# A graph network on one core: the copy-out of the first convolution's tiles in two instructions, deeper rings, moved loads, respaced steps

## The chip, the cores and the metric

The kernel runs on one core of a Trainium2 chip. The metric is the time of one execution on the device in microseconds (us). Lower is better. The profile is of one execution and names the engines PE (TensorE, matmuls), DVE (VectorE), ACT (ScalarE), POOL (GpSimd) and SP (SyncE, which issues DMAs).

## What is computed

A graph of 6250 nodes with 128 features has 106250 edges, sorted by destination node. Two layers follow one another. The first is a pair of graph convolutions, the second a message layer over the edges:

```
h = relu(layernorm(x))
def gcn(x, W, b):
    h = x @ W                                  # self-loops are added to the edges
    dinv = rsqrt(degree)
    msgs = h[s] * (dinv[s] * dinv[d])
    return segment_sum(msgs, d) + b
x = x + gcn(relu(gcn(h, W1, b1)), W2, b2)
h = relu(layernorm(x))
msg = relu(concat(h[src], edge_attr) @ W_msg + b_msg)
u = concat(h, segment_mean(msg, dst)) @ W_upd + b_upd
x = x + relu(layernorm(u) * gamma + beta + h)
```

## The kernel before

Edges are taken in 104 supertiles of 1024, each of eight tiles of 128. The two graph convolutions need, for each destination, the sum over its edges of rows of the source table. Of each eight supertiles five are summed "densely" and three by gathering.

**Dense.** The 40 tiles of five supertiles make up one strip: a matrix `[source within block, 50 source blocks (49 and one for padding), 320 destinations]`, which counts edges. Edges of a tile lie in a window of 12 destinations. For each tile, `tile` on DVE makes one-hot rows (`lo_oh`, `key_oh`, and `carry_oh` for the tile before). `build` on PE multiplies them into a window of 600 counts in PSUM, in two banks of 300 (25 source blocks times 12 destinations each). ACT copies the window into the strip at the tile's destination offset (L848). There are two windows in PSUM, used in turn. `apply` on PE then multiplies the node table, in three bf16 parts, with the strip: 49 blocks times 3 matmuls of 320 columns.

**Gathered.** POOL issues eight indirect DMAs (L616) per supertile. DVE makes one-hots (`one_hot_gather`), PE multiplies (`aggregate`, L1173), and DVE adds the result into `acc` (`add_gather`, L1638).

The first convolution runs in 13 periods q = 0 to 12 of 40 steps t. In a period PE builds strip q and at the same time applies strip q - 1, and ACT, DVE and PE each walk the same steps in their own program order. A fourteenth turn applies the last strip. From q = 3 on, a unit of work on finished nodes (`second_z`, `second_relu`, `second_mm`, `second_part0`, `second_rest`, `second_part1`, `second_part2`, `second_own`) is woven in. It passes from DVE to ACT to PE to ACT to DVE to ACT to DVE to PE. A step waits for the one before it, and whatever follows a waiting step on its engine waits with it. Each strip, 4 MB, is stored to memory when its period ends, and the second convolution (L616 and L1156 again, with strips loaded) follows. The message layer (L645, L1288, L1308) comes last, and the change leaves it alone.

The rings set how far DVE may run ahead of PE:

```python
KR, LR = 4, 5                       # slots for key_oh and carry_oh, and for lo_oh
if T >= KR:
    dve.wait_ge(s_built, T - KR + 1)
```

## Time and profile before

| What | us |
|---|---|
| Median of three runs | 2385.19 (2381.02 to 2386.4) |
| The profiled execution, its own time | 2386.69 |
| Its span in the trace | 2384.8 |
| PE busy | 1749.3 (73%) |
| POOL busy | 1396.0 (59%) |
| DVE busy | 1132.2 (47%) |
| ACT busy | 834.4 (35%) |

Busy time is the time in which the engine has an instruction in work. The shares are averages over stages that have different limits, so what a change in one stage is worth has to be read in that stage. The first convolution's periods lie between 223.9 and about 835 us of the span.

### The profile page before, as it was taken

How to read it: one execution, taken by the hardware profiler on the slowest of the kernel's cores; microseconds unless marked ns; L12 is line 12 of the kernel's file. 1: busy time of each engine (PE TensorE's matmuls, PEld its weight loads, DVE VectorE, ACT ScalarE, POOL GpSimd, SP SyncE). 2: the span in 40 equal slices, each digit the busy share in tenths (PEclk: the TensorE clock that was granted, in tenths of full speed). 3: DMA queues.
4: the chain of work that ended last, by engine and by line, in shares of the span. 5: the costliest groups of instructions: out<-in, count | busy, mean ns of one | idle time of the engine just before them, and what ended most of it. 6: DMA issues, size and time to landing. Idle time of an engine off the chain costs nothing.

```text
span 2384.8 us, 42825 instructions
## 1 busy us (share of the span) xinstructions
PE 1749.3 (73%) x13649; PEld 1448.2 (61%) x13649; DVE 1132.2 (47%) x4217; ACT 834.4 (35%) x1724; POOL 1396.0 (59%) x1477
## 2 busy tenths in 40 slices
PE   2995888888888847888887476666766576667674
PEld 2994556565556635666665466665666576557664
DVE  3846766776777611333333233443343434433443
ACT  1647666666666610111110122222222222222222
POOL 0001754445535207777774677777777777777775
PEclk9986898999899978899998687777777777777776
DMA  3003454334534384777773853343433344333441
GB/s 80 1 0 103 147 181 149 131 131 149 189 124 136 112 304 157 243 261 261 260 262 103 244 151 106 110 110 101 115 110 106 105 109 114 109 102 106 110 110 46
DMA packets 237230, 330.71 MB, mean 139 GB/s; under 512 B 27842, under 2 KB 202417, under 8 KB 233697
## 3 DMA queue, kind: packets, MB, share of 16 engines
q1 hardware_dynamic: 172260, 208.45, 26.1%
q0 software_dynamic: 56576, 115.96, 17.9%
q10 hardware_dynamic: 8188, 3.92, 0.7%
q8 instruction: 84, 1.38, 0.2%
q14 instruction: 122, 0.99, 0.1%
HBM read 249.28 MB, written 78.95 MB: 138 GB/s over the span
## 4 chain that ended last, share of the span: by engine, by line
POOL 34%; PE 28%; issue 18%; DMA 6%; DVE 6%; ACT 4%; DVEq 2%; ACTq 0%; SPq 0%; POOLq 0%
POOL gbuf L645 26%; PE banks L1156 11%; POOL gbuf L616 8%; PE banks L1145 5%; DMA gbuf<-table,idx_ring 4%; PE banks L989 3%; ACT arena L848 2%; PE banks L1173 2%; DMA arena<-in_src 1%; DVEq L1633 1%; PE banks L1288 1%; PE banks L1149 1%; PE banks L1013 1%; PE banks L1308 1%; DVE unit L1543 0%
## 5 line engine op out<-in xcount | busy, mean ns | idle before, releaser
L616 POOL DMA_INDIRECT gbuf<-table,idx_ring x624 | 599.9, 961 | 678.2 <-ACT idx_ring L823 406.9
L645 POOL DMA_INDIRECT gbuf<-table,idx_ring x832 | 790.6, 950 | 293.1 <-issue 246.9
L1156 PE MATMUL banks<-arena 128*128 128x320 bf16 x3822 | 637.7, 310 | 7.5 <-issue 5.1
L848 ACT ACTIVATE arena<-banks 128x600 f32 x520 | 376.5, 724 | 209.0 <-PE banks L1149 139.8
L1156 PEld LDWEIGHTS banks<-arena 128*128 128x128 bf16 x3822 | 348.7, 100 | 131.4 <-issue 7.8
L1288 PE MATMUL banks<-oh,gbuf 128*128 128x75 f32 x1664 | 264.0, 316 | 219.9 <-ACT gbuf L939 219.3
L1288 PEld LDWEIGHTS banks<-oh,gbuf 128*128 128x128 f32 x1664 | 247.9, 231 | 230.9 <-issue 230.9
L1308 PE MATMUL banks<-w_edge,arena 128*128 128x128 f32 x1664 | 287.3, 343 | 103.7 <-ACT arena L929 103.4
L1795 DVE TENSOR_TENSOR gbuf<-banks,gbuf 128x512 f32<-128x512 f32 x208 | 141.4, 690 | 446.2 <-DMA gbuf<-table,idx_ring 411.3
L1308 PEld LDWEIGHTS banks<-w_edge,arena 128*128 128x128 f32 x1664 | 266.5, 252 | 131.9 <-issue 94.4
L1145 PE MATMUL banks<-key_oh,lo_oh 128*128 128x300 bf16 x1040 | 238.1, 316 | 94.6 <-DVE carry_oh L1619 74.6
L939 ACT ACTIVATE gbuf<-gbuf 128x512 f32<-128x512 f32 x208 | 128.8, 629 | 357.4 <-DVE gbuf L1795 357.4
L929 ACT ACTIVATE arena<-banks 128x512 f32<-128x512 f32 x208 | 118.5, 596 | 321.9 <-PE banks L1298 277.8
L1616 DVE TENSOR_SCALAR key_oh<-iota_key,hi_key 128x600 bf16<-128x600 f16 x520 | 196.9, 379 | 0.0
L1759 DVE TENSOR_SCALAR oh<-iota_w,rel_col 128x75 f32<-128x75 f32 x832 | 174.8, 283 | 36.7 <-issue 36.2
L1145 PEld LDWEIGHTS banks<-key_oh,lo_oh 128*128 128x128 bf16 x1040 | 87.7, 102 | 163.7 <-DVE carry_oh L1619 108.7
L1615 DVE TENSOR_SCALAR lo_oh<-iota_key,lo_key 128x128 bf16<-128x128 f16 x520 | 138.9, 267 | 92.7 <-PE banks L1149 47.5
L1298 PE MATMUL banks<-ident,arena 128*128 128x128 f32 x832 | 159.4, 357 | 22.8 <-DMA arena<-in_edge_attr 20.5
L1298 PEld LDWEIGHTS banks<-ident,arena 128*128 128x128 f32 x832 | 140.8, 197 | 23.9 <-DMA arena<-in_edge_attr 13.4
L1149 PEld LDWEIGHTS banks<-carry_oh,lo_oh 128*128 128x128 bf16 x1014 | 107.3, 106 | 42.8
L1629 DVE TENSOR_SCALAR oh<-iota_w,rel_col 128x75 bf16<-128x75 f32 x624 | 130.1, 281 | 2.5 <-ACT acc L794 0.9
L1619 DVE TENSOR_SCALAR carry_oh<-iota_carry,carry_key 128x50 bf16<-128x50 f16 x507 | 127.6, 252 | 0.0
(193 smaller groups left out, 1425.3 us busy)
## 6 DMA issues: line engine op xcount, KB each, us to landing
arena<-in_edge_attr SPq DMA_DIRECT2D x104, 512.0 KB
strips_dram<-arena SPq DMA_DIRECT2D x13, 4000.0 KB
arena<-strips_dram SPq DMA_DIRECT2D x13, 4000.0 KB, 14.1
gbuf<-table,idx_ring POOLq DMA_INDIRECT x1456, 2.6
table<-arena SPq DMA_DIRECT2D x12, 384.0 KB, 4.5
table<-split_buf SPq DMA_DIRECT2D x12, 384.0 KB, 2.7
arena<-table SPq DMA_DIRECT2D x12, 384.0 KB, 5.8
dinv_bc<-dinv_dram SPq DMA_DIRECT2D x12, 256.0 KB, 8.1
```

Source lines behind the costliest of these rows:

```text
L616: pool.indirect_dma_start(out=G_split[:, u, j, :], out_offset=None, in_=split_tables[ph], in_offset=bass.IndirectOffsetOnAxis(ap=idx_ring[ ...
L645: pool.indirect_dma_start(out=G[:, u, j, :], out_offset=None, in_=msg_table, in_offset=bass.IndirectOffsetOnAxis(ap=idx_ring[:, u, j:j + 1 ...
L848: act.activation(strips[q % 2][:, :, bass.ds(off, WT)].rearrange("p (a h) w -> p a h w", a=2), windows[T % 2].rearrange("p a (h w) -> p a ...
L1145: last = pe.matmul(win[:, a, :], lo_oh[:, T % LR, :], key_oh[:, T % KR, a * HH * WT:(a + 1) * HH * WT], start=True, stop=t == 0)
L1156: last = pe.matmul(bank[:, 0:WS], splits[:, h, part, :], strip[:, h, :], start=h == 0 and part == 0, stop=h == HI - 1 and part == PARTS - 1)
L1288: last = pe.matmul(banks[6 + u % 2][:, 0:W], G[:, u, j, :], oh[:, u % 2, j, :], start=j == 0, stop=j == TILES - 1)
L1298: last = pe.transpose(banks[half][:, k * P:(k + 1) * P], edges[:, u, 4 * half + k, :], ident[:, :])
L1308: last = pe.matmul(banks[2 + 2 * (u % 2) + half][:, k * P:(k + 1) * P], edgeT[:, half, k * P:(k + 1) * P], w_edge[:, :], start=True, stop= ...
L1615: dve.tensor_scalar(lo_oh[:, T % LR, :], iota_key[:, 0:P], lo_key[:, q, r, j:j + 1], None, ALU.is_equal)
L1616: last = dve.tensor_scalar(key_oh[:, T % KR, :], iota_key[:, :], hi_key[:, q, r, j:j + 1], None, ALU.is_equal)
L1759: last = dve.tensor_scalar(row, iota_w[:, :, 0:W // WR], rel, None, ALU.is_equal)
L1795: dve.tensor_tensor(rows, q3(banks[2 + 2 * (u % 2) + half]), rows, ALU.add).then_inc(s_msum, 1)
```

## The change

A window is copied by two ACT instructions of 25 source blocks each in place of one of 50. Each counts on `s_moved` by itself, and PE waits for each half of a window by itself before it overwrites it. The rings get 6 and 8 slots. DVE's `load_bases` reads the eight node numbers of a period in one load in the middle of the period before, and `add_dense` takes its number from a register in place of a load of its own. `add_gather` and `add_dense` at the start of a period move from steps 1 and 2 to 4 and 5. `apply` starts at step 5 in place of 3. The clearing of the strip's last columns goes from DVE to POOL, behind the gathers of the period's second supertile. The unit's steps are placed further apart.

```diff
-        KR, LR = 4, 5
+        KR, LR = 6, 8
...
+                        if ph == 0 and u == 1:
+                            q = m // GS
+                            if q == 0:
+                                pool.wait_ge(s_relcol, 1)
+                            if q >= 2:
+                                pool.wait_ge(s_applied, q - 1)
+                                pool.wait_ge(s_strip_st[q % 2], 16 * (q // 2))
+                            pool.memset(strips[q % 2][:, :, TAIL_COL:WS], 0.0).then_inc(s_tail, 1)
...
-                            act.wait_ge(s_moved, T)
-                        act.activation(strips[q % 2][:, :, bass.ds(off, WT)].rearrange("p (a h) w -> p a h w", a=2),
-                                       windows[T % 2].rearrange("p a (h w) -> p a h w", w=WT), ACT.Copy).then_inc(s_moved, 1)
+                            act.wait_ge(s_moved, 2 * T - 1)
+                        act.activation(strips[q % 2][:, 0:HH, bass.ds(off, WT)],
+                                       windows[T % 2][:, 0, :].rearrange("p (h w) -> p h w", w=WT), ACT.Copy).then_inc(s_moved, 1)
+                        if t:
+
+                            act.wait_ge(s_moved, 2 * T)
+                        act.activation(strips[q % 2][:, HH:HB, bass.ds(off, WT)],
+                                       windows[T % 2][:, 1, :].rearrange("p (h w) -> p h w", w=WT), ACT.Copy).then_inc(s_moved, 1)
...
-                            if t == 5:
+                            if t == 7:
                                 second_relu(n)
-                            if t == 11:
+                            if t == 13:
                                 second_part0(n)
-                            if t == 15:
+                            if t == 19:
                                 second_part1(n)
-                            if t == 28:
+                            if t == 34:
                                 second_own(n)
...
-                    if T >= 2:
-                        pe.wait_ge(s_moved, T - 1)
                     for a in range(2):
+                        if T >= 2:
+
+                            pe.wait_ge(s_moved, 2 * (T - 2) + a + 1)
                         last = pe.matmul(win[:, a, :], lo_oh[:, T % LR, :], key_oh[:, T % KR, a * HH * WT:(a + 1) * HH * WT],
                                          start=True, stop=t == 0)
...
-                FROM = 3
+                FROM = 5
...
-                            if t == 8:
+                            if t == 10:
                                 second_mm(n)
-                            if t == 24:
+                            if t == 31:
                                 second_own(n)
...
-                def load_bases(q):
-                    dve.load(bases, base_row[0:1, PER * q + DS:PER * q + PER])
+                def load_bases(k):
+
+                    dve.load(bases[k % 2], base_row[0:1, PER * (k % NPER):PER * (k % NPER) + PER])
+                    dve.reg_mov(dense_base[k % 4], bases[k % 2][0])
...
-                        if t == 1 and q >= 1:
+                        if t == 4 and q >= 1:
                             add_gather(GS * q - 1)
-                        if t == 2:
-                            if q >= 2:
-                                add_dense(q - 2, banks[4])
-                            if q < NPER:
-                                load_bases(q)
+                        if t == 5 and q >= 2:
+                            add_dense(q - 2, banks[4])
...
-                            if t == 10:
-                                if q >= 2:
-                                    dve.wait_ge(s_applied, q - 1)
-                                    dve.wait_ge(s_strip_st[q % 2], 16 * (q // 2))
-                                dve.memset(strips[q % 2][:, :, TAIL_COL:WS], 0.0).then_inc(s_tail, 1)
...
+                            if t == 22:
+                                load_bases(q + 1)
...
-                            if t == 3:
+                            if t == 6:
                                 second_z(n)
-                            if t == 12:
+                            if t == 19:
                                 second_rest(n)
-                            if t == 18:
+                            if t == 27:
                                 second_part2(n)
```

What the diff doesn't show is the order that results. On DVE, at the start of period 3, the rows before are these. The first tensor operation is `add_gather` (into `acc`, from bank 6 or 7), three operations each are a tile, and the second operation into `acc` is `add_dense`:

```order
L1638 TENSOR_TENSOR acc<-acc,banks 128x75
L1615 TENSOR_SCALAR lo_oh<-iota_key,lo_key 128x128
L1616 TENSOR_SCALAR key_oh<-iota_key,hi_key 128x600
L1619 TENSOR_SCALAR carry_oh<-iota_carry,carry_key 128x50
L1643 TENSOR_LOAD base_row
L1643 ISA x2
L1645 ISA
L1645 TENSOR_TENSOR acc<-acc,banks 128x320
L1633 TENSOR_LOAD base_row
L1615 TENSOR_SCALAR lo_oh<-iota_key,lo_key 128x128
```

At the same place they now read as follows, where the first row of `lo_oh` is that of tile 4 and not of tile 1:

```order
L1630 TENSOR_SCALAR lo_oh<-iota_key,lo_key 128x128
L1631 TENSOR_SCALAR key_oh<-iota_key,hi_key 128x600
L1634 TENSOR_SCALAR carry_oh<-iota_carry,carry_key 128x50
L1655 ISA
L1655 TENSOR_TENSOR acc<-acc,banks 128x75
L1630 TENSOR_SCALAR lo_oh<-iota_key,lo_key 128x128
L1631 TENSOR_SCALAR key_oh<-iota_key,hi_key 128x600
L1634 TENSOR_SCALAR carry_oh<-iota_carry,carry_key 128x50
L1662 ISA
L1662 TENSOR_TENSOR acc<-acc,banks 128x320
```

Both loads are gone from between the two additions, and five tiles stand ahead of the first addition in place of two.

On ACT, in the middle of the convolution, a copy-out and a unit step (L773, `second_relu`) read so before, with the semaphores waited for:

```order
L848 ISA [waits s_moved,s_built]
L848 ACTIVATE arena<-banks 128x50x12
L848 ISA [waits s_moved,s_built]
L848 ACTIVATE arena<-banks 128x50x12
L773 ACTIVATE unit<-unit,b_col 128x512 [waits s_u1_z]
```

And so now:

```order
L856 ISA [waits s_moved,s_built]
L856 ACTIVATE arena<-banks 128x25x12
L861 ISA [waits s_moved]
L861 ACTIVATE arena<-banks 128x25x12
L781 ACTIVATE unit<-unit,b_col 128x512 [waits s_u1_z]
```

Each copy has become two of half the size. Before, a copy waited for the copy just ahead of it; now it waits for the one before that.

On POOL a difference at the start of the convolution shows where the clearing has gone (24 gathers are a period's):

```order
-L616 DMA gbuf<-table,idx_ring 128x384 x624
+L616 DMA gbuf<-table,idx_ring 128x384 x16
+L627 MEMSET arena 128x50x44
+L616 DMA gbuf<-table,idx_ring 128x384 x24
+L627 MEMSET arena 128x50x44
```

The first clearing stands behind 16 gathers, each later one behind 24 more.

## Rows read from the trace of the kernel before

**Rows 1.** Windows: PE, PEld, DVE, ACT, POOL busy, granted clock, DMA share, GB/s.
```profile
223.90:264.90 41.00, 31.36 (x236) 21.05 (x236) 31.88 (x144) 30.22 (x46) 30.49 (x32) 0.63 0.31 86
...
900.00:1300.00 400.00, 342.36 (x3023) 256.79 (x3021) 141.96 (x573) 37.66 (x108) 291.12 (x307) 0.92 0.68 226
```

**Rows 2.** Timeline of PE: the last aggregate of periods 0, 2 and 12.
```profile
262.04 1.70 PE L1173 MATMUL banks<-oh,gbuf 128*128 128x75 bf16 x24
...
347.66 1.01 PE L1173 MATMUL banks<-oh,gbuf 128*128 128x75 bf16 x24
...
835.20 1.01 PE L1173 MATMUL banks<-oh,gbuf 128*128 128x75 bf16 x24
```

**Rows 3.** Waits from 223.9 to 835 us: us in total, times, longest.
```profile
PE banks L1145 <- DVE carry_oh L1619: 74.6, 28, 4.5
...
PE banks L1145 <- ACT arena L848: 15.2, 30, 1.3
```

**Rows 4.** Timeline of PE in period 7: start, duration, instruction, idle time before it.
```profile
550.57 0.68 PE L1145 MATMUL banks<-key_oh,lo_oh 128*128 128x300 bf16 x2 [4.23 <-DVE carry_oh L1619]
...
557.17 1.05 PE L1088 MATMUL banks<-w,unit 128*128 128x128 f32 x8
...
564.26 0.43 PE L1145 MATMUL banks<-key_oh,lo_oh 128*128 128x300 bf16 x2 [2.36 <-DVE carry_oh L1619]
...
577.00 0.83 PE L1097 MATMUL banks<-ident_bf,split_buf 128*128 128x128 bf16 x12
...
589.63 0.42 PE L1145 MATMUL banks<-key_oh,lo_oh 128*128 128x300 bf16 x2
...
589.94 0.57 PE L1156 MATMUL banks<-arena 128*128 128x320 bf16 x3
590.35 0.42 PE L1145 MATMUL banks<-key_oh,lo_oh 128*128 128x300 bf16 x2
```

**Rows 5.** Timeline of DVE in the same period.
```profile
546.55 0.49 DVE L1645 TENSOR_TENSOR acc<-acc,banks 128x320 f32 x1 [0.85 <-issue]
549.83 0.25 DVE L1615 TENSOR_SCALAR lo_oh<-iota_key,lo_key 128x128 bf16<-128x128 f16 x1 [2.79 <-issue]
...
562.49 1.12 DVE L1543 SCALAR_TENSOR_TENSOR unit<-banks,dinv,split_buf 128x128 f32<-128x128 f32 x4 [3.08 <-ACT split_buf L783]
```

**Rows 6.** Register loads, by tile: duration in ns, least/median/most.
```profile
L1633 DVEq TENSOR_LOAD <-base_row x26: 753/1244/2827, 215.3 to 1265.4; - x26
...
L836 ACTq TENSOR_LOAD <-offset_row x65: 537/547/2321, 223.9 to 827.9; - x65
```

**Rows 7.** Timeline of ACT in period 7.
```profile
554.23 0.67 ACT L848 ACTIVATE arena<-banks 128x600 f32 x1 [0.57 <-PE banks L1149]
554.80 0.71 ACT L773 ACTIVATE unit<-unit,b_col 128x512 f32<-128x512 f32 x1
...
561.34 1.12 ACT L783 ACTIVATE split_buf<-banks,dinv 128x128 bf16<-128x128 f32 x4
562.32 0.70 ACT L848 ACTIVATE arena<-banks 128x600 f32 x1
...
583.86 0.81 ACT L848 ACTIVATE arena<-banks 128x600 f32 x1 [0.18 <-ACT arena L848]
```

**Rows 8.** The page's costliest groups: the copy-out of a window.
```profile
L848 ACT ACTIVATE arena<-banks 128x600 f32 x520 | 376.5, 724 | 209.0 <-PE banks L1149 139.8
```

**Rows 9.** Windows of 4 us, columns as in Rows 1.
```profile
228.00:232.00 4.00, 3.19 (x19) 1.84 (x17) 3.56 (x18) 3.33 (x5) 3.09 (x4) 0.50 0.32 85
...
548.00:552.00 4.00, 1.43 (x8) 0.84 (x9) 2.17 (x9) 0.53 (x1) 3.09 (x4) 0.50 0.96 408
```

**Rows 10.** Groups by line: a POOL memset of 960 bf16 elements a partition.
```profile
L592 POOL MEMSET acc<- 128x960 bf16 x1 | 0.9, 892 | 0.0
```

**Rows 11.** Timeline of POOL: the first and the sixteenth gather of period 0.
```profile
224.97 1.11 POOL L616 DMA_INDIRECT gbuf<-table,idx_ring  x1 [218.75 <-ACT idx_ring L823]
...
244.04 0.96 POOL L616 DMA_INDIRECT gbuf<-table,idx_ring  x1 [0.30 <-issue]
```

More of the change, by code:

```diff
@@ L518, in _ @@
                         store_second(n)
-                    sp.wait_ge(s_moved, DT * (q + 1))
+                    sp.wait_ge(s_moved, 2 * DT * (q + 1))
                     sp.dma_start(strips_dram[q], strips[q % 2].rearrange("p h w -> p (h w)")).then_inc(s_strip_st[q % 2], 16)
@@ L1191, in _ @@
                             if reach(t - 1) == 0:
-                                pe.wait_ge(s_moved, DT * q)
+                                pe.wait_ge(s_moved, 2 * DT * q)
                                 if q >= 2:
@@ L1605, in base_of @@
                 return nc.s_assert_within(value, 0, N - 1, skip_runtime_bounds_check_because="a base is the number of a node")
-            bases = [dve.alloc_register(f"base{g}") for g in range(GS)]
+            bases = [[dve.alloc_register(f"base{k}_{r}") for r in range(PER)] for k in range(2)]
+            dense_base = [dve.alloc_register(f"dense_base{k}") for k in range(4)]
             with dve.If(nwin == 1):
@@ L1630, in one_hot_gather @@
                     last.then_inc(s_foh, 1)
-                def load_bases(q):
-                    dve.load(bases, base_row[0:1, PER * q + DS:PER * q + PER])
+                def load_bases(k):
+                    dve.load(bases[k % 2], base_row[0:1, PER * (k % NPER):PER * (k % NPER) + PER])
+                    dve.reg_mov(dense_base[k % 4], bases[k % 2][0])
                 def add_gather(M):
-                    base = dve.snap(bases[M % GS], min_val=0, max_val=N - 1)
+                    base = dve.snap(bases[M // GS % 2][DS + M % GS], min_val=0, max_val=N - 1)
                     dve.wait_ge(s_fagg, M + 1)
@@ L1642, in add_dense @@
                 def add_dense(k, bank):
-                    base = dve.value_load(base_row[0:1, PER * (k % NPER):PER * (k % NPER) + 1], min_val=0, max_val=N - 1)
+                    base = dve.snap(dense_base[k % 4], min_val=0, max_val=N - 1)
                     dve.wait_ge(s_applied, k + 1)
@@ L1646, in add_dense @@
                     dve.wait_ge(s_dense, k + 1)
+                load_bases(0)
                 for q in range(NPER + 1):
@@ L1697, in _ @@
                         add_dense(NPER + q - 1, banks[4 - (q - 1) % 2])
-                    load_bases(q)
                     if n >= 0:
@@ L1710, in _ @@
                     add_gather(GT + GS * q + 1)
+                    if q < NPER - 1:
+                        load_bases(NPER + q + 1)
                 add_gather(2 * GT - 1)
```

## The prediction

> **What bounds the kernel now.** The table of windows comes first, to find which stage has room. In the 400 us from 900 on, which is the second convolution, POOL has 307 gathers in work for 291 us [rows 1], and each gather has another 0.30 us of issue behind it [rows 11]. That is 307 x 1.25 = 384 of 400 us, so POOL's issue bounds that stage and moving DVE's loads there changes nothing. What can move lies in the first convolution.
>
> Its pace is read from PE's timeline, from one period's last aggregate to the next. From 262.04 to 347.66 there are two periods of 42.8 us, and from 347.66 to 835.20 ten of 48.75 us, those with a unit [rows 2]. Period 0, without `apply`, takes 41.0 us in its window [rows 1].
>
> The waits then say who is late. PE's builds sat idle 74.6 us for DVE's one-hots in only 28 waits, and 15.2 us for ACT's copies [rows 3]. PE's timeline shows two stalls in a period: 4.23 us at its start and 2.36 us in the middle [rows 4]. DVE's timeline names both causes. At the start DVE idles 0.85 us for `add_dense`'s load and then 2.79 us for `load_bases` [rows 5]; that load takes 0.75 us at its fastest and 2.8 at its slowest [rows 6]. At this time the strip of the last period is being stored, with DMA at 0.96 of its capacity [rows 9]. In the middle DVE waits 3.08 us in `second_rest` for ACT's `second_part0` [rows 5], while the ring lets PE have at most four tiles.
>
> **How low a period can go.** At full clock PE spends 0.31 us from a build to the next instruction and 0.41 us on three matmuls of `apply` (589.63, 589.94, 590.35) [rows 4]. With 40 builds, 49 blocks, three aggregates of at most 1.01 us [rows 2] and two unit steps of 1.05 and 0.83 us [rows 4] this is 12.4 + 20.1 + 3.0 + 1.9 = 37.4 us. The last three lean on modelled ends, so this is high by up to half a microsecond. The present 48.75 us are then 11.4 more: 6.6 of the two stalls, some 4 of half clock behind them (the clock stood at 0.50 in the stall at 548 to 552 us [rows 9]; I take 4 us at half speed behind each, 2 us lost, as an estimate), and the rest is PE held back by ACT's copies.
>
> **The change, part by part.**
>
> *Start of a period.* DVE now has tiles 0 to 4 made before it waits for the last aggregate, and no load stands between the additions. Behind the aggregate it owes an addition (0.25 us and its acknowledgement, say 0.45), tile 5 (three operations, 0.6 us), `add_dense` (0.49 + 0.35) and tile 6 (0.6): 2.5 us, in which PE has five tiles to build. So the 4.23 us stall goes. It doesn't go to zero. PE has six builds and no `apply` there, and runs at ACT's pace: the first two at once, the others about 0.72 us apart (below), 3.8 us where its own work is 6 x 0.31 = 1.9. Left over: 1.9 us.
>
> *Middle.* `second_rest` moves to step 19, six steps behind `second_part0` at 13, and the ring holds six tiles. ACT is done about 1.9 us after PE's build 13 (a copy, then the 1.12 us of `second_part0` [rows 7]), when PE has four tiles left. The 2.36 us stall goes. The new cluster on DVE (one-hots at 16 and 24, `second_rest` at 19, an addition at 20, the load at 22) is 1.6 + 1.6 + 1.0 + 0.45 + 0.6 to 2.0 us beside 12 tiles of 0.6, at most 13.9 us, against some 11 us of PE over steps 16 to 27, and the lead of five to six tiles (about 4.5 us) covers it, barely at the upper end.
>
> *The load.* Eight registers in place of three. ACT's load of eight takes 0.547 us [rows 6], DVE's load of three at least 0.753: I take 0.6 to 2.0 us (eight thirds of the latter), in mid-period, where no strip is stored. Either lies under the lead, so it adds nothing to the sum.
>
> *ACT's copies.* A copy takes 0.67 us, 0.724 on the mean of 520 [rows 8], and 0.18 us pass until the next, since it waits for its own predecessor [rows 7]: 0.90 us a tile. Where another instruction follows, the two overlap: `second_relu` starts 0.57 us after the copy ahead of it (554.23, 554.80), and four instructions of 128 columns and the next copy start 0.98 us apart (561.34, 562.32), 0.245 each [rows 7]. Between 128 and 600 columns a line gives 0.36 us for 300. The new waits are for the instruction before the last, and the copy at 562.32 [rows 7] shows that such a wait lets it start while its predecessor runs. So a tile costs 0.72 us, 0.77 with the slow copies, in place of 0.90. If the halves did not overlap, each would take about 0.45 + 0.18 us and a tile 1.25. I take 0.77: the rows of overlap are the same engine, source and kind of wait. ACT's period is then 31 us and 3 us of unit, below PE's. PE's remaining waits for it during `apply` are an estimate of 0.3 us.
>
> The Trainium skill has a rule against this split ("VectorE: DVE Perf Modes", the TRN2 errata: "many small tiles pay it per-tile"; ScalarE from PSUM 172 + N cycles at 1.2 GHz, so 0.79 us for two halves against 0.64 for one). By that the tile gets slower by 0.15 us. Its page "ScalarE: Activation LUTs" has the other side, 93 ns of overlap between instructions back to back. The trace bears out both: the fixed part is there, and the present kernel's self-wait pays more than it.
>
> *The clearing.* On POOL it stands behind the gathers filled at step 30 and so runs at the period's border. DVE gives up 0.97 us of its own. The nearest row is 892 ns for 960 bf16 [rows 10], and the order lists 50 x 44 = 2200 elements, so 2.04 us, or 1.0 if issued as words. It is needed only at step 20, so POOL's own time costs nothing. If it holds up DVE's one-hots it does so where DVE has just owed 2.5 us. I allow 0.7 us (0 to 2.0). The Trainium skill ("SBUF — State Buffer", who interferes with whom) has GpSimd and a DVE instruction in a two-port mode exclude each other for whole instructions; by that it is up to 2.0 us.
>
> *Period 0.* The clearing now waits for 16 gathers, from 224.97 to 245.0 [rows 11], and ends near 247. ACT wants it at step 20, which it would reach near 242. So about 4 to 5 us are lost, which the faster copies (40 x 0.13) give back: nothing gained or lost, +-3.
>
> *The clock.* In period 0 PE's builds alone, with no long stall, ran at 0.50 [rows 9]. The 3.8 us of builds at each period's start are such work, so in about half of the periods the half clock may still come, for 2 us: 0.9 us on the mean.
>
> Sum of a period with a unit: 37.4 + 1.9 + 0.3 + 0.7 + 0.9 = 41.2, less the 0.4 by which the floor is high, 40.8: saved 48.75 - 40.8 = 7.95, ten times, 79.5. Periods 1 and 2: 40.8 - 1.9 (no unit) = 38.9 against 42.8, saved 7.8 for both. The fourteenth turn loses a load of about 1 us. Together 88 us. The profiled execution's 2386.7 become 2298.7; the median of the runs lies 1.5 below it, so 2297.
>
> **Rivals.**
> *A second bound on DVE.* DVE's own work is 24 us of tiles, 4.8 of one-hots, 2.3 of unit, 2.0 of additions and 0.6 to 2.0 of load, up to 35 of 41 us. With 2.0 us of clearing in its way and the dear load it falls behind at steps 9 and 25, each stall of 1 to 1.5 us bringing half clock again: 45 us a period, 37 + 5 saved, 2343. For it speaks that the sum leaves 4 us of air only; against it that its lead is largest just where the burdens come. 22%.
> *ACT becomes the bound (slower).* The halves don't overlap: 40 x 1.25 + 3 = 53 us a period, 50 in those without a unit and in period 0: 10 x 4.25 + 2 x 7.2 + 9 = +66, 2451. It decides once a tile costs more than (48.75 - 3) / 40 = 1.14 us. The overlap at 554.80 and 562.32 speaks against it [rows 7]. The skill's rule of the fixed cost per instruction, above, points this way. 7%.
> *The stalls only move.* Another link (the gathers' landing, `second_own`) is late by as much: 2385 +- 4. Against it: the two causes that PE's builds wait for [rows 3] are both dealt with. 3%.
> *Lower still.* The clock holds and the clearing costs nothing: 39 us a period, 2275. 10%.
>
> Mine has 58%, with its own range 2278 to 2325. The range of 8 in 10 runs from 2267 to 2350. About 0.2% (5 us) is what a measurement of this kernel can tell from no change. Faster 0.90, same 0.02, slower 0.08.
>
> **What would show it.** PE's period from aggregate to aggregate at 40 to 42 us from period 3 on; no PE idle time over 1 us for a one-hot; ACT's copies of 300 columns 0.33 to 0.40 us apart in pairs; the load in mid-period under 2 us; one wait of ACT of several us at tile 20 of period 0; the second convolution and the message layer unchanged within 2 us. I am wrong if the copies show idle time between halves, or if DVE's timeline shows no lead at steps 9 and 25.

## The result, and the profile after

The changed kernel takes 2286.92 us (median of four runs, 2284.05 to 2290.39) against 2383.11 us of the kernel before (four runs, 2379.91 to 2386.4): a ratio of 0.9597, with a 95% interval of 0.9576 to 0.9618. The forecast was 2297 us. The profiled execution took 2287.65 us with a span of 2285.7 us.

Engines and the copy-out, from the page of the profile after (the last rows answer to [rows 8]):

```profile
PE 1701.2 (74%) x13649; PEld 1425.9 (62%) x13649; DVE 1145.1 (50%) x4204; ACT 835.0 (37%) x2244; POOL 1426.9 (62%) x1490
...
L856 ACT ACTIVATE arena<-banks 128x300 f32 x520 | 234.9, 452 | 113.9 <-PE banks L1163 83.3
...
L861 ACT ACTIVATE arena<-banks 128x300 f32 x520 | 231.4, 445 | 0.2
```

The copies' durations add up to 466.3 us in 1040 halves, where 520 whole ones took 376.5 [rows 8]: each half pays its own fixed part. Yet ACT's busy time, in which overlapping instructions count once, is 835.0 us and was 834.4. The second half has 0.2 us of idle time ahead of it in 520 instances; it runs partly under the first.

PE's timeline after, the last aggregates of periods 0, 2 and 12 (as [rows 2]):

```profile
260.80 1.01 PE L1187 MATMUL banks<-oh,gbuf 128*128 128x75 bf16 x24
...
335.69 1.01 PE L1187 MATMUL banks<-oh,gbuf 128*128 128x75 bf16 x24
...
739.74 1.01 PE L1187 MATMUL banks<-oh,gbuf 128*128 128x75 bf16 x24
```

The ten periods with a unit take 40.41 us each in place of 48.75, the two without 37.4 in place of 42.8. Of the 99.1 us by which the span is shorter, 83.5 lie in the ten periods, 10.7 in the two, 1.2 lie ahead of the end of period 0 (PE's first build is 1.4 us earlier, at 222.5), and 3.6 behind the last period (1.1 of them in the fourteenth turn, 2.5 spread over the 1500 us of later stages, which the change leaves alone).

Windows after, of periods 0, 2 and 9, and of 400 us of the second convolution (columns as in [rows 1]):

```profile
222.50:260.80 38.30, 26.69 (x207) 15.70 (x208) 32.07 (x141) 27.36 (x83) 29.02 (x29) 0.78 0.27 71
298.35:335.69 37.34, 36.13 (x380) 26.61 (x377) 33.73 (x147) 29.20 (x84) 28.94 (x30) 1.00 0.56 186
577.98:618.45 40.47, 38.21 (x400) 28.11 (x398) 35.69 (x153) 31.16 (x91) 25.87 (x26) 1.00 0.53 178
800.00:1200.00 400.00, 343.82 (x3031) 257.96 (x3031) 142.51 (x573) 37.29 (x107) 295.41 (x310) 0.93 0.68 227
```

In period 9 PE is busy 38.2 of 40.5 us. Over periods 1 to 12 the granted clock is 1.00 (2.4 GHz) in ten and 0.96 in two; in period 0 it is 0.78. The second convolution keeps its pace. One period of the kernel before (period 7, which holds the stalls of [rows 4]), in the same view:

```profile
543.58:592.49 48.91, 41.34 (x400) 29.03 (x397) 35.17 (x154) 31.08 (x51) 23.39 (x25) 0.90 0.43 149
```

Waits after, 223.9 to 760 us (as [rows 3]):

```profile
PE banks L1159 <- ACT arena L856: 13.7, 24, 4.5
PE banks L1159 <- DVE carry_oh L1634: 12.9, 27, 1.2
```

The wait for one-hots fell from 74.6 us, longest 4.5 us [rows 3], to 12.9 us, longest 1.2 us. What is left at a period's border stands in the timeline of period 9:

```profile
579.12 0.23 DVE L1655 TENSOR_TENSOR acc<-acc,banks 128x75 f32 x1 [1.78 <-PE banks L1187]
579.39 2.67 DVE L1630 TENSOR_SCALAR lo_oh<-iota_key,lo_key 128x128 bf16<-128x128 f16 x1
579.56 2.65 DVE L1631 TENSOR_SCALAR key_oh<-iota_key,hi_key 128x600 bf16<-128x600 f16 x1
...
580.05 1.96 POOL L627 MEMSET arena<- 128x2200 bf16 x1
...
582.49 0.45 PE L1159 MATMUL banks<-key_oh,lo_oh 128*128 128x300 bf16 x2 [0.18 <-DVE carry_oh L1634]
...
585.01 0.43 PE L1159 MATMUL banks<-key_oh,lo_oh 128*128 128x300 bf16 x2 [0.53 <-DVE carry_oh L1634]
...
587.56 0.43 PE L1159 MATMUL banks<-key_oh,lo_oh 128*128 128x300 bf16 x2 [0.54 <-DVE carry_oh L1634]
```

POOL's clearing takes 1.96 us, and two one-hot instructions that take 0.25 and 0.37 us elsewhere end only when it has ended. PE has tiles in hand and waits just 0.18 us at this point. But the tiles in hand are then used up: PE waits 0.53 us for tile 7, behind `second_z`, and 0.54 us for tile 9, behind the gathered one-hots of step 8.

In period 0 the clearing comes late, as was foreseen:

```profile
243.72 1.96 POOL L627 MEMSET arena<- 128x2200 bf16 x1
245.80 0.42 ACT L856 ACTIVATE arena<-banks 128x300 f32 x1 [4.54 <-POOL arena L627]
...
246.36 0.66 PE L1159 MATMUL banks<-key_oh,lo_oh 128*128 128x300 bf16 x2 [4.53 <-ACT arena L856]
```

### The profile page after: what moved, and what is told of

Same layout as the page of the kernel before. It is cut to its first block, busy times and chain, and to the rows that moved or that the text cites. A ratio compares the mean times of both kernels' runs of the same rounds, so it can differ in the third digit from the quotient of the medians.

```text
span 2285.7 us, 43850 instructions
## 1 busy us (share of the span) xinstructions
PE 1701.2 (74%) x13649; PEld 1425.9 (62%) x13649; DVE 1145.1 (50%) x4204; ACT 835.0 (37%) x2244; POOL 1426.9 (62%) x1490
## 4 chain that ended last, share of the span: by engine, by line
POOL 42%; PE 24%; issue 19%; DMA 5%; DVE 5%; SPq 2%; ACT 1%; POOLq 0%; ACTq 0%; DVEq 0%
POOL gbuf L653 30%; POOL gbuf L616 11%; PE banks L1170 10%; PE banks L1159 5%; PE banks L1002 4%; DMA gbuf<-table,idx_ring 3%; PE banks L1187 2%; DMA arena<-in_src 2%; SPq L566 1%; DMA arena<-in_edge_attr 1%; PE banks L1026 1%; PE banks L1163 1%; DVE key_oh L1631 1%; DVE oh L1644 1%; DVE carry_oh L1634 0%
## 5 line engine op out<-in xcount | busy, mean ns | idle before, releaser
L1170 PE MATMUL banks<-arena 128*128 128x320 bf16 x3822 | 612.3, 303 | 6.4 <-issue 5.2
L1302 PE MATMUL banks<-oh,gbuf 128*128 128x75 f32 x1664 | 257.2, 310 | 227.7 <-ACT gbuf L952 227.4
L1302 PEld LDWEIGHTS banks<-oh,gbuf 128*128 128x128 f32 x1664 | 241.2, 225 | 238.6 <-issue 238.4
L1322 PEld LDWEIGHTS banks<-w_edge,arena 128*128 128x128 f32 x1664 | 259.8, 246 | 134.1 <-issue 96.1
L856 ACT ACTIVATE arena<-banks 128x300 f32 x520 | 234.9, 452 | 113.9 <-PE banks L1163 83.3
L1159 PE MATMUL banks<-key_oh,lo_oh 128*128 128x300 bf16 x1040 | 230.1, 297 | 32.8 <-ACT arena L856 13.7
L861 ACT ACTIVATE arena<-banks 128x300 f32 x520 | 231.4, 445 | 0.2
L1631 DVE TENSOR_SCALAR key_oh<-iota_key,hi_key 128x600 bf16<-128x600 f16 x520 | 221.3, 426 | 0.0
L1630 DVE TENSOR_SCALAR lo_oh<-iota_key,lo_key 128x128 bf16<-128x128 f16 x520 | 165.3, 318 | 34.1 <-PE banks L1163 23.6
L1159 PEld LDWEIGHTS banks<-key_oh,lo_oh 128*128 128x128 bf16 x1040 | 96.1, 98 | 93.2 <-DVE carry_oh L1634 33.0
L1634 DVE TENSOR_SCALAR carry_oh<-iota_carry,carry_key 128x50 bf16<-128x50 f16 x507 | 143.4, 283 | 0.0
```

The source lines that it names most:

```text
L856: act.activation(strips[q % 2][:, 0:HH, bass.ds(off, WT)], windows[T % 2][:, 0, :].rearrange("p (h w) -> p h w", w=WT), ACT.Copy).then_inc ...
L861: act.activation(strips[q % 2][:, HH:HB, bass.ds(off, WT)], windows[T % 2][:, 1, :].rearrange("p (h w) -> p h w", w=WT), ACT.Copy).then_in ...
L1159: last = pe.matmul(win[:, a, :], lo_oh[:, T % LR, :], key_oh[:, T % KR, a * HH * WT:(a + 1) * HH * WT], start=True, stop=t == 0)
L1170: last = pe.matmul(bank[:, 0:WS], splits[:, h, part, :], strip[:, h, :], start=h == 0 and part == 0, stop=h == HI - 1 and part == PARTS - 1)
L1302: last = pe.matmul(banks[6 + u % 2][:, 0:W], G[:, u, j, :], oh[:, u % 2, j, :], start=j == 0, stop=j == TILES - 1)
L1322: last = pe.matmul(banks[2 + 2 * (u % 2) + half][:, k * P:(k + 1) * P], edgeT[:, half, k * P:(k + 1) * P], w_edge[:, :], start=True, stop= ...
```

## The experiments

Theory 1, the prediction's: each period held two stalls with separate causes, one at its start (the register loads between the additions) and one in the middle (a unit step one step behind the one it waits for), with half clock behind each; and the halved copy-out is cheaper because it no longer waits for its immediate predecessor. Theory 2: the split does most of it. Theory 3: a deeper ring does most of it. Twelve kernels were run in three groups, each beside the kernel before on the same chip. It took 2380.4 us beside the first four told here, 2382.15 us beside the split, rings and spacing alone and the better version, and 2380.66 us beside the load at the period's start, the loads alone and the two runs on the start. A difference between two ratios, given below in us, is uncertain by about 6 us either way. Periods are told from one period's last aggregate on PE to the next, in the profiled execution.

### The changed kernel with one part undone

**One copy per tile.** The rest of the change stays; PE then waits for whole windows again.

```diff
-act.activation(strips[q % 2][:, 0:HH, ...], windows[T % 2][:, 0, :] ...)
-act.wait_ge(s_moved, 2 * T)
-act.activation(strips[q % 2][:, HH:HB, ...], windows[T % 2][:, 1, :] ...)
+act.activation(strips[q % 2][:, :, ...], windows[T % 2] ...)
```

> The changed kernel, with one copy per tile again (600 columns, waiting for its predecessor); rings, loads, clearing and spacing stay changed. Theory 1 (the saving comes from the two stalls of DVE and the half clock behind them): a tile of ACT costs 0.90 us again, 36 us plus 3 of unit a period, and the six builds at a period's start run at that pace, so about 42.5 us a period in place of 40.4, total about 2315 us. Theory 2 (the saving comes from the copies): the periods go back to 46 us or more, total 2350 or more.

Measured: 2309.56 us, ratio 0.9706 (0.9688 to 0.9724). That is 26 us above the changed kernel by the ratios. The ten periods take 41.6 us each, the two without a unit 40.1, and period 0 takes 41.4 from PE's first build in place of 38.3. So within the whole change the split is worth 1.2 us in a period with a unit and 2.6 to 3.1 us in one without. Theory 2 falls: most of the gain is there without the split.

**Small rings.**

```diff
-        KR, LR = 6, 8
+        KR, LR = 4, 5
```

> The changed kernel with rings of 4 and 5 slots again. Theory 1: at a period's start PE has one or two tiles fewer in hand while DVE does its additions and is held up by POOL's clearing, so a stall of 1 to 2 us comes back there with 1 to 2 us of half clock; the middle stall stays away, since it was removed by the distance of the steps. About 43 us a period, total about 2317. Theory 2 (copies alone): 2290.

Measured: 2302.87 us, ratio 0.9667 (0.965 to 0.9684), 17 us above the changed kernel; periods of 41.59 us. About half of what was expected. The trace has the stall at the start that was expected, smaller, and at the clearing's place:

```profile
589.02 2.74 DVE L1631 TENSOR_SCALAR key_oh<-iota_key,hi_key 128x600 bf16<-128x600 f16 x1
...
589.60 1.95 POOL L627 MEMSET arena<- 128x2200 bf16 x1
...
591.96 0.43 PE L1159 MATMUL banks<-key_oh,lo_oh 128*128 128x300 bf16 x2 [0.81 <-DVE carry_oh L1634]
```

In the ten periods with a unit this wait is 0.75 to 1.18 us; in the changed kernel no wait at this place is over 0.5.

**Each half waits for its own predecessor.** Two instructions of 300 columns as in the change, with the kind of wait that the copy had before.

```diff
-act.wait_ge(s_moved, 2 * T - 1)
+act.wait_ge(s_moved, 2 * T)
 act.activation(... first half ...)
-act.wait_ge(s_moved, 2 * T)
+act.wait_ge(s_moved, 2 * T + 1)
 act.activation(... second half ...)
```

> The changed kernel, in which each half copy waits for the half copy just ahead of it in place of the one before that, so two copies can't overlap on ACT. If the overlap is what makes two halves cheaper than one whole: 0.43 + 0.18 = 0.61 us a half, 1.22 a tile, 52 us a period, total about 2437 us, slower than the kernel before. Rival (it is PE's release by halves that counts, and ACT has slack): below 2310.

Measured: 2435.66 us, ratio 1.0236 (1.0215 to 1.0257), slower than the kernel before, with periods of 51.6 us. ACT's timeline in this run:

```profile
592.51 0.42 ACT L856 ACTIVATE arena<-banks 128x300 f32 x1 [1.42 <-PE banks L1161]
593.06 0.42 ACT L859 ACTIVATE arena<-banks 128x300 f32 x1
593.66 0.42 ACT L856 ACTIVATE arena<-banks 128x300 f32 x1 [0.18 <-ACT arena L859]
```

And in the changed kernel, period 9:

```profile
588.57 0.44 ACT L856 ACTIVATE arena<-banks 128x300 f32 x1
...
588.88 0.44 ACT L861 ACTIVATE arena<-banks 128x300 f32 x1
...
589.29 0.43 ACT L856 ACTIVATE arena<-banks 128x300 f32 x1
...
589.61 0.42 ACT L861 ACTIVATE arena<-banks 128x300 f32 x1
```

One half takes 0.42 to 0.44 us in both. With the wait for the instruction before the last, the second half starts 0.31 us after the first, while that one still runs. With the wait for its immediate predecessor the starts are 0.55 and 0.60 us apart, a tile 1.15 us. What the split costs or gives hangs on the two wait lines. A whole copy with a wait for the instruction before the last was not run. In this kernel it would let two tiles' copies into the same source blocks overlap, while of the halves the two that overlap write different source blocks.

**Clearing on DVE.** The POOL memset goes, and DVE clears at step 10 as before.

> The changed kernel with the clearing of the last columns on DVE at step 10 again. Theory 1 (POOL's clearing of 1.95 us holds up DVE's one-hots by up to 2.65 us and ACT by 4.5 us in period 0): 4.5 us back in period 0, and up to 1 us a period from two waits of 0.53 us for one-hots, so 2272 to 2283. Rival (DVE is short of time, so its own 0.97 us costs more than the block): 2287 to 2300.

Measured: 2271.97 us, ratio 0.9547 (0.9531 to 0.9563), 12 us below the changed kernel (16.6 us between the spans of the two profiled executions), which makes this move a loss inside a gain. The one-hots for the keys, grouped over the run, first of the changed kernel and then of this one (least/median/most in ns):

```profile
L1631 DVE TENSOR_SCALAR key_oh<-iota_key,hi_key x520: 356/368/2852, 215.5 to 734.2; 128x600 bf16<-128x600 f16 x174
```
```profile
L1623 DVE TENSOR_SCALAR key_oh<-iota_key,hi_key x520: 355/369/596, 217.3 to 720.1; 128x600 bf16<-128x600 f16 x174
```

Without the POOL memset none takes over 0.6 us, and PE's two waits of 0.53 us for DVE are gone. The ten periods fall to 39.34 us. Period 0 takes 32.4 us from PE's first build in place of 38.3, since its wait for the clearing is gone. The two periods without a unit stay as they were (75.5 us together against 74.9): there the lead covers the hold-up.

**The load back at the period's start.** Its form (eight numbers), the rings and all else as changed.

```diff
+                        if t == 5 and q < NPER:
+                            load_bases(q + 1)
-                            if t == 22:
-                                load_bases(q + 1)
```

> The changed kernel, with DVE's load of the eight node numbers back at the start of the period, right behind add_dense, where the finished strip is being stored; its form, the rings and all else as changed. Theory 1 (the place made the load slow: a register load under the strip's store takes 2 us and more, and with the DVE load of a later place that eats the lead of the rings): load 1.5 to 2.8 us, DVE late by 1 to 2 us in each of ten periods, with some of the clock lost behind it: 2300 to 2317 us. Rival (a load of eight aligned numbers is cheap wherever it stands, or the ring's lead covers it): 2285 to 2291 us.

Measured: 2318.11 us, ratio 0.973 (0.9714 to 0.9747), 32 us above the changed kernel by the ratios, and just over the top of what was expected. The loads of the first convolution, first of the changed kernel and then of this one:

```profile
L1649 DVEq TENSOR_LOAD <-base_row x16: 594/598/1635, 213.6 to 851.3; - x16
```
```profile
L1649 DVEq TENSOR_LOAD <-base_row x15: 596/1832/1871, 214.1 to 848.9; - x15
```

The same load takes 0.60 us in mid-period and 1.83 under the strip's store. The period's start in this run:

```profile
557.67 0.47 DVE L1662 TENSOR_TENSOR acc<-acc,banks 128x320 f32 x1
...
560.12 0.26 DVE L1630 TENSOR_SCALAR lo_oh<-iota_key,lo_key 128x128 bf16<-128x128 f16 x1 [1.98 <-issue]
...
561.05 0.68 PE L1159 MATMUL banks<-key_oh,lo_oh 128*128 128x300 bf16 x2 [2.20 <-DVE carry_oh L1634]
```
```profile
561.00:565.00 4.00, 3.95 (x19) 2.34 (x20) 4.00 (x20) 2.18 (x5) 2.85 (x3) 0.50 0.95 315
```

DVE idles 1.98 us for the load, PE 2.20 us for DVE, and the clock stands at 0.50 for the next 4 us. One load of a microsecond and a quarter more costs 2.5 us a period (42.9 against 40.4). It meets no lead: the changed kernel already waits 0.53 us for DVE at this place, behind the additions and the clearing's hold-up.

### The kernel before with one part of the change

**The split alone** (both copies and their waits, nothing else).

> The kernel before, with nothing changed but the two copies per tile and PE's wait for each half. The two stalls of DVE are in no way touched. Theory 1 (stalls): the faster copies show where ACT sets the pace, which is period 0 (40 tiles from 0.90 to about 0.65 us, some 9 us), the tiles at each period's start and the coupling later, 1.5 us a period: 9 + 18, about 2353. Theory 2 (copies bring the most): 2320 or less.

Measured: 2364.8 us, ratio 0.992 (0.990 to 0.994). Saved are 17 us, where 27 (9 + 18) were expected: in the trace 5.0 in period 0 (33.1 us from PE's first build in place of 38.1), 3.0 on the mean of the two periods without a unit, and 1.2 in each with one (47.59). These add up to 22.6; the spans of the two profiled executions differ by 21.0.

**The rings alone** (6 and 8 slots).

> The kernel before, with nothing changed but rings of 6 and 8 slots. DVE still stops at steps 1 and 2 for its additions and loads and at step 12 for a step that ACT does at 11, so a deeper ring has no tiles to hold at either place. Theory 1: 2373 to 2382. Rival (the ring alone gives the lead): 2340 or less.

Measured: 2382.29 us, ratio 1.0000 (0.9988 to 1.0011): nothing. PE's waits for the one-hots are the same as before [rows 3]:

```profile
PE banks L1145 <- DVE carry_oh L1619: 76.0, 29, 4.6
```

At the border DVE waits for PE's last aggregate with two tiles made ahead, and in the middle for ACT's `second_part0`, which stands one step earlier, with one. More slots change neither. Theory 3 falls.

**The unit's spacing alone** (the steps of `second_relu`, `second_mm`, `second_part0`, `second_rest` and the others placed as in the change; `second_z` at 6).

> The kernel before, with nothing changed but the places of the unit's steps (relu 7, part0 13, part1 19, own 34 on ACT; mm 10, own 31 on PE; z 6, rest 19, part2 27 on DVE); additions and loads stay at steps 1 and 2. The middle stall of 2.36 us and about 2 us of half clock behind it go in ten periods: about 2338. Rival (the wait moves to another step of the unit, or the ring of 4 is too short): 2365 or more.

Measured: 2347.8 us, ratio 0.9852 (0.9832 to 0.9872); 34 us saved where 44 (ten times 4.36) were expected; periods of 45.15 us. PE's timeline has the start's stall and no longer the middle one:

```profile
536.68 0.68 PE L1145 MATMUL banks<-key_oh,lo_oh 128*128 128x300 bf16 x2 [4.31 <-DVE carry_oh L1619]
```

**The loads alone** (eight numbers in one load at step 22, kept in registers; no load between the additions, which stay at steps 1 and 2).

```diff
+                    dve.load(bases[k % 2], base_row[0:1, PER * (k % NPER):PER * (k % NPER) + PER])
+                    dve.reg_mov(dense_base[k % 4], bases[k % 2][0])
...
-                            if q < NPER:
-                                load_bases(q)
...
+                            if t == 22:
+                                load_bases(q + 1)
```

> The kernel before, with only the loads changed: the eight numbers are loaded in the middle of the period before and kept in registers, and both loads between the additions are gone; the additions stay at steps 1 and 2, apply starts at 3, rings 4 and 5. Theory (the two loads, 0.85 and 2.79 us of DVE in the traced period, make most of the 4.23 us stall): it shrinks by about 3.3 us, with half clock behind it: 2320 to 2342 us. Rival (the place of the additions, behind one tile of lead, makes the stall, and the loads only ride on it): 2370 or more.

Measured: 2330.38 us, ratio 0.9784 (0.9768 to 0.9801), 50 us saved, the most of any part; periods of 44.24 us. The start and the middle of a period:

```profile
515.83 0.23 DVE L1641 TENSOR_TENSOR acc<-acc,banks 128x75 f32 x1 [2.51 <-PE banks L1173]
516.10 0.41 DVE L1616 TENSOR_SCALAR lo_oh<-iota_key,lo_key 128x128 bf16<-128x128 f16 x1
...
516.73 0.47 DVE L1648 TENSOR_TENSOR acc<-acc,banks 128x320 f32 x1
517.24 0.25 DVE L1616 TENSOR_SCALAR lo_oh<-iota_key,lo_key 128x128 bf16<-128x128 f16 x1
...
518.09 0.30 PE L1145 MATMUL banks<-key_oh,lo_oh 128*128 128x300 bf16 x1 [0.64 <-DVE carry_oh L1620]
...
529.50 1.13 DVE L1543 SCALAR_TENSOR_TENSOR unit<-banks,dinv,split_buf 128x128 f32<-128x128 f32 x4 [2.50 <-ACT split_buf L783]
531.28 0.43 PE L1145 MATMUL banks<-key_oh,lo_oh 128*128 128x300 bf16 x2 [2.40 <-DVE carry_oh L1620]
```

The 4.23 us stall [rows 4] has shrunk to 0.64, with the additions where they were. The middle stall stands at 2.40. It is the mirror image of the run with the spacing alone.

**Loads and the additions' place** (the additions at steps 4 and 5, `apply` from step 5, `second_z` at 6).

> The kernel before, with only the period's start changed: the eight numbers loaded once in the middle of the period before and kept in registers, add_gather and add_dense at steps 4 and 5, apply from step 5, second_z at 6. Rings 4 and 5, one copy per tile, the unit's other steps and the clearing as before. Theory (the start's stall is worth 3 to 4 us a period, and the half clock behind it some more, but four slots cannot cover the additions in full): about 2350 us (2338 to 2362), a stall of 1 to 2 us left at the start. Rival (the start was not the cause, or the stall only moves into the middle): 2375 or more.

Measured: 2334.34 us, ratio 0.9795 (0.9777 to 0.9814): not faster than the loads alone, and below the 2338 to 2362 us that were expected. The stall of 1 to 2 us at the start that was expected to remain isn't there (no wait there is over 0.8 us); the middle one is.

**The same with rings of 6 and 8.**

> The run with only the start changed, and rings of 6 and 8 slots on top. The deeper rings alone gave nothing (2382.3 against 2382.2 us). Theory (they are worth something only once five tiles stand ahead of the additions): the start's stall goes and the clock behind it comes back: about 2334 us (2325 to 2343), 10 to 20 below the start alone. Rival (the rings are worth nothing here either): within 4 us of the run with the start alone.

Measured: 2332.97 us, ratio 0.98 (0.9781 to 0.9819). The rival holds: the rings give nothing here. The trace says why: DVE reaches `second_rest` sooner and waits longer there (48.5 us in the ten periods, 41.9 with the small rings), and PE stalls as before.

```profile
530.19 1.12 DVE L1543 SCALAR_TENSOR_TENSOR unit<-banks,dinv,split_buf 128x128 f32<-128x128 f32 x4 [4.44 <-ACT split_buf L783]
531.97 0.43 PE L1145 MATMUL banks<-key_oh,lo_oh 128*128 128x300 bf16 x2 [2.38 <-DVE carry_oh L1620]
```

### A better version

The changed kernel with the clearing on DVE, `apply` from step 3, and `add_dense` at step 3 ahead of `add_gather` at step 4:

```diff
-                FROM = 5
+                FROM = 3
...
+                        if t == 3 and q >= 2:
+                            add_dense(q - 2, banks[4])
                         if t == 4 and q >= 1:
                             add_gather(GS * q - 1)
```

> The changed kernel with the clearing on DVE at step 10, and in addition the dense addition at step 3, ahead of the gathered one at 4, and apply from step 3 on. If what is left above PE's own work is the six builds at ACT's pace at a period's start: four builds in place of six, 0.7 us less a period, 12 periods, about 2264. Rival (PE then waits at step 3 for the dense addition, or ACT is the bound later in the period): 2272 or more.

Measured: 2264.19 us, ratio 0.9501 (0.9475 to 0.9526). The ten periods take 38.70 us each, 0.64 less than with the clearing on DVE alone. This is the fastest version.

### The parts together

Against the kernel before on the same chip the parts alone save 17.4 us (split), 0 (rings), 34.4 (spacing) and 50.3 (loads), 102 together. The whole change saves 96. The move of the clearing costs 12 of it, and the rings, worth nothing alone, are worth 17 once the two stalls are gone and the clearing holds DVE up.

In the periods with a unit the parts alone save 1.16 (split), 3.60 (spacing) and 4.51 us (loads) of 48.75. That leaves 39.5 us, and the change with the clearing on DVE has 39.34.

## Why the prediction was right

It named the two stalls, their causes and the size of the period, and the time came out 10 us below it. Two of its terms missed in opposite directions, so the number is a little better than its parts. By its steps:

- **The floor and the start.** Floor less its 0.4, start and coupling to ACT were 37.0 + 1.9 + 0.3 = 39.2 us. With the clearing on DVE the period is 39.34. That checks the sum; of its terms the start is borne out separately: four builds in place of six take 0.64 us off the period, where a third of the 1.9 is 0.63.
- **The clearing's hold-up** was taken as 0.7 us (0 to 2.0); it measures 40.41 - 39.34 = 1.07 us a period, about what PE's two waits of 0.53 us add up to. Its duration, 2.04 us by the row of 960 elements [rows 10], is 1.95. The lock is the one that the Trainium skill states ("SBUF — State Buffer", who interferes with whom): GpSimd and a DVE instruction in a two-port mode exclude each other for whole instructions. The trace agrees in that a one-hot instruction beside the memset takes 2.65 us in place of 0.37.
- **The clock** was the term that missed: 0.9 us a period for half clock behind the builds at the start. The granted clock is 1.00 in ten of periods 1 to 12 and 0.96 in the other two, so the term is next to 0. With the clearing's this makes 40.8 - 0.9 + 0.4 = 40.3, where 40.41 was measured. The estimate came from period 0, where builds alone ran at 0.50 between 228 and 232 us [rows 9], and carrying it over to a period's start was the step that failed. The pace of the copies is not the reason. The run with one copy per tile has the old pace at both places, and half clock only in period 0 (first row; the others are a period's start):

```profile
230.00:234.00 4.00, 2.96 (x17) 1.74 (x18) 3.38 (x16) 3.33 (x5) 3.09 (x4) 0.50 0.30 82
```
```profile
553.60:557.60 4.00, 2.50 (x40) 1.97 (x37) 2.83 (x5) 2.49 (x5) 3.34 (x3) 1.00 0.89 341
557.60:561.60 4.00, 3.08 (x27) 1.96 (x28) 3.96 (x17) 3.38 (x6) 2.79 (x3) 1.00 1.11 463
```

  At a period's start the builds follow on full work at 1.00. In period 0 of the changed kernel the first builds have 1.00 too (24 instructions in 4 us in place of 19), and 0.50 comes behind a wait of 2.84 us for a gather:

```profile
229.00:233.00 4.00, 3.26 (x24) 1.73 (x22) 4.00 (x21) 3.96 (x13) 3.08 (x4) 1.00 0.26 74
...
236.70 0.94 PE L1187 MATMUL banks<-oh,gbuf 128*128 128x75 bf16 x12 [2.84 <-DMA gbuf<-table,idx_ring]
```

  Behind a stall of 2.2 us the half clock did come, in the run with the load at the start.
- **The half clock behind the old stalls** was put at 2 us for each of the two. The spacing alone takes away a stall of 2.3 us and saves 3.6 us a period; the loads alone take 3.6 us off the start's stall (4.2 to 0.6) and save 4.5. What lay behind the stalls was thus 1.3 and 0.9 us, half clock included. The forecast was added up from the floor and not from these, so it didn't suffer, but the expectation for the spacing did.
- **Periods without a unit** were put at 38.9 and take 37.4. The same missing clock term is 0.9 of it, and the clearing costs nothing there, which is the other 0.7.
- **Period 0:** nothing, +-3, from a wait of 4 to 5 us against faster copies. The wait is 4.54 us, the clearing's whole price here 5.9 (38.3 against 32.4), and the split alone gives 5.0, so the two cancel as foreseen. From PE's first build the period takes 38.3 us after and 38.1 before. That build stands between 222.5 and 224.7 us in the traces, whatever was changed behind it, so its 1.4 us are not the change's.
- **ACT's copies:** a tile at 0.77 us, the halves 0.36 apart. They are 0.32 apart at the median of 520, and a tile takes 0.60 to 0.63 at its fastest. At a period's start, where the copies set the pace, the halves are 0.30 to 0.37 apart and a tile takes 0.63 to 0.77, so there the size was right.
- **The rival that ends slower** had halves that do not overlap, a tile of 1.25 us, 2451 us, and the turning point at 1.14 us a tile. The run with the old kind of wait has 1.15 us a tile and comes out at 1.024 of the time before, as ACT then binds. The fixed cost per instruction that the Trainium skill has in its table ("VectorE: DVE Perf Modes", the TRN2 errata) is there: the copies' durations rose by 24% in sum, 0.90 us for two halves against 0.72. Its rule against many small tiles is told there of instructions that read SBUF, and these read PSUM. The other page ("ScalarE: Activation LUTs", 93 ns of overlap back to back) has what hides it, and the wait lines decide whether it may; in the rows of period 9 the second half starts 0.11 to 0.13 us before the first ends.
- **The second bound on DVE** appeared in small. At step 9 DVE has no lead, which the prediction had named as a sign against itself: PE waits 0.54 us for tile 9, in place of the rival's 1 to 1.5, and no half clock follows in that period. At step 25 there is no such wait. The longest wait for a one-hot is 1.2 us, where none over 1 was to be seen.
- **The load** was bounded between 0.6 and 2.0 us "in mid-period, where no strip is stored". It is 0.60 there and 1.83 under the store: both bounds exist, and the place decides.

The later stages, which were to stay within 2 us, came out 2.5 us shorter; the runs don't say why.

Four expectations of the experiments were off in size. The small rings were to cost about twice as much as they did; the split and the spacing alone gave 17 and 34 us where 27 and 44 were expected; the start's part gave 46 where about 31 were. Why the rings are worth 17 us with the whole change and nothing with the start's part is in part open. The middle stall accounts for the second, and the trace of the small rings puts their loss behind the clearing's hold-up; a run with small rings and the clearing on DVE, which would settle how much of it, was not made.

## What to carry to other kernels

When one engine stalls for another, follow the late engine's own timeline to what it waits for, and count how many steps it stands ahead of the waiting engine at that place: a deeper ring gives nothing while a wait on a third engine stands one step behind its source. Keep register loads away from the stretch in which a large store runs. Look for what a moved instruction holds up on another engine: here the clearing on POOL spared DVE 0.97 us a period and cost the period 1.07, and period 0 another 5.9. A copy-out may be split where the engine has room, provided each piece waits for the instruction before the last and not for its own predecessor; the same split with the other wait turned a gain of 4% into a loss of 2.4%.

## What the hardware showed that was not expected

- A register load's time differs with what the DMA queues carry: eight numbers took 0.60 us in mid-period and 1.83 us while a 4 MB strip was being stored (DMA share 0.95), from the same tile. In the second convolution of the changed kernel, at a DMA share of 0.68, they took 0.60 again. The runs moved the load and not the store, so this is a match of places, not a test of the store alone. Eight numbers in one load (0.60) take less than three did at their fastest (0.75 [rows 6]); a single one takes 0.30 in the message layer:

```profile
L1789 DVEq TENSOR_LOAD <-base_row x104: 299/305/326, 1240.4 to 2270.4; - x104
```

- The DVE instruction held by the POOL memset had started 0.49 us before it by the records (579.56 and 580.05) and still ended 0.20 us after it. Which of the two held the other, and from when, the records don't say.
- ACT needs 0.13 to 0.18 us from the end of one instruction to the start of the next when the second waits for the first (the rows of the run with the old kind of wait), a third or so of a copy of 300 columns.
